# K and the normalised output transposed by DMAs instead of TensorE, with weight pieces and transposes ordered by waits

### Which function is being tuned?

```python
xn = _layernorm(x, axis=-1)                      # x: (8, 4096, 1024), one batch per core
q = phi(xn @ W_Q.T); k = phi(xn @ W_K.T); v = xn @ W_V.T     # 8 heads x 64
def step(carry, inp):                            # over the tokens
    S = g4 * S + jnp.einsum('bhi,bhj->bhij', kt, vt)
    z = g3 * z + kt
    num = jnp.einsum('bhij,bhi->bhj', S, qt)
    den = jnp.sum(z * qt, axis=-1, keepdims=True) + EPS
    return ((S, z), num / den)
gate = sigmoid(xn @ W_g_w.T + W_g_b)
s = (outputs * gate).reshape(b, t, H * DK) @ W_O.T
h = jnp.square(jax.nn.relu(xn @ W_fc.T)); y = h @ W_proj.T
# five steps of mem = 0.9 * mem + y - reset; spk = mem > 1; the mean of the spikes
x = x + s * silu(mean_of_spikes)
```

### What was edited?

K of a stage (KF, features by tokens) is transposed by DMAs into new tiles KT and KTL, one DMA for each 128 of the 512 features; k2 reads them instead of the PSUM bank. The normalised output YN of the chunks up to 27 is transposed by a DMA into YB, and VectorE gates it in place, one chunk later than before; the last four chunks keep the transpose on TensorE. The tiles KT lie in the room of the pj weights' first pieces, so 18 pieces (fc 0 to 15, pj 2 and 3) are asked for in the attention part, by the list ASKED: one in every second chunk, more in the last stage but one. GpSimd waits for the landing of a transpose before it asks for a piece, and SyncE waits for the landing of the piece before it starts that chunk's transposes.

```diff
--- before.py
+++ after.py
@@ -112,6 +112,9 @@
     QG = [sb(f"QG{i}", FH, BF16, a_vk) for i in range(2)]
     SB = sb("SB", 4 * 65, BF16, a_vk)
     SD = sb("SD", 4 * 65, F32, a_vk)
+
+    KT = [sb(f"KT{i}", 4 * FH, BF16, pj_region(2 * i, 2 * i + 2)) for i in range(2)]
+    KTL = sb("KTL", 4 * FH, BF16, pj_region(14, 16))
     XR[NS % 2] = XRF0 = sb("XRB", 8 * SW, BF16, pj_region(28, 32))
     a_t1, a_t2 = list(main), list(main)
     QF = [sb(f"QF{i}", 4 * SW, BF16, a_t1) for i in range(2)]
@@ -151,12 +154,14 @@
     d_xs = [sem(f"d_xs{i}") for i in range(2)]
     d_ys = [sem(f"d_ys{i}") for i in range(2)]
     d_xt = [sem(f"d_xt{i}") for i in range(2)]
+    d_kt = [sem(f"d_kt{i}") for i in range(4)]
+    d_yt = [sem(f"d_yt{i}") for i in range(2)]
     d_xl, d_yl = sem("d_xl"), sem("d_yl")
     d_xo = [sem(f"d_xo{i}") for i in range(3)]
     d_out = [sem(f"d_out{i}") for i in range(3)]
 
-    p_xt, p_kt, p_sc, p_ca, p_g, p_o, p_st, p_yt, p_lg = [
-        sem("p_" + n) for n in ("xt", "kt", "sc", "ca", "g", "o", "st", "yt", "lg")]
+    p_xt, p_sc, p_ca, p_g, p_o, p_st, p_yt, p_lg = [
+        sem("p_" + n) for n in ("xt", "sc", "ca", "g", "o", "st", "yt", "lg")]
     v_bn, v_xr, v_k2, v_at, v_qf, v_kf, v_dn, v_rc, v_yn, v_sb, v_yb, v_su, v_nl = [
         sem("v_" + n) for n in
         ("bn", "xr", "k2", "at", "qf", "kf", "dn", "rc", "yn", "sb", "yb", "su", "nl")]
@@ -234,6 +239,24 @@
 
         return (a_xn0, c + 1) if c < NX0 else (g_xn, c - NX0 + 1)
 
+    def ktok(s):
+        return KTL if s == NS - 1 else KT[s % 2]
+
+    def yturned(c):
+
+        return c < NCH - 4
+
+
+
+    EARLY = list(range(16)) + [18, 19]
+    ASKED = [0]
+    for k in range(4 * (NS - 1)):
+        ASKED.append(min(ASKED[-1] + ((1, 2, 1, 2)[k % 4] if k >= 4 * (NS - 2)
+                                      else (1, 0, 1, 0)[k % 4]), len(EARLY)))
+
+    def piece_sem(n):
+        return (d_fc + d_pj)[n]
+
     def fbank(f):
         return bank[gbank(NG + f)]
 
@@ -275,12 +298,6 @@
                 m = e.matmul(bank[gbank(g)], XR[s % 2][:, lo:lo + CH],
                              wv[:, dk * FH:(dk + 1) * FH], start=dk == 0, stop=dk == 7)
             m.then_inc(p_g, 1)
-
-        def ktr(c):
-            kf = tok(KF[c // 4 % 2], c, 4)
-            for k in range(4):
-                m = e.transpose(TB[:, k * P:(k + 1) * P], kf[:, k, :], identb)
-            m.then_inc(p_kt, 1)
 
         def scores(c):
             kf, qf = tok(KF[c // 4 % 2], c, 4), tok(QF[c // 4 % 2], c, 4)
@@ -466,9 +483,6 @@
                 if i == 0:
                     e.wait_ge(v_kf, 4 * s)
                 if ca:
-                    e.wait_ge(v_yb, ca)
-                ktr(ca)
-                if ca:
                     e.wait_ge(v_at, ca)
                 else:
                     e.wait_ge(a_th, 3)
@@ -488,9 +502,11 @@
                 outs(ca)
                 group("g")
                 e.wait_ge(v_yn, ca + 1)
+                e.wait_ge(v_k2, ca + 1)
                 state(ca)
-                e.wait_ge(v_k2, ca + 1)
-                ytr(ca)
+                if not yturned(ca):
+                    e.wait_ge(v_yb, ca)
+                    ytr(ca)
 
 
         for f in range(16, 32):
@@ -688,9 +704,15 @@
                 )._wait_ge(a_ex, n + 1).then_inc(pdone(n)[0], 1)
 
         def k2(c):
-            e.tensor_tensor(out=tiles(K2[c % 2], H, DKH), in0=tiles(TB, H, DKH),
+            s, lo = c // 4, c % 4 * FH
+            if c % 4 == 0:
+                for i in range(4):
+                    e.wait_ge(d_kt[i], 16 * (s + 1))
+            if c >= 2:
+                e.wait_ge(p_st, c - 1)
+            e.tensor_tensor(out=tiles(K2[c % 2], H, DKH), in0=tiles(ktok(s)[:, lo:lo + FH], H, DKH),
                             in1=KGC[:].unsqueeze(2).to_broadcast([P, H, DKH]), op=ALU.mult
-                            )._wait_ge(p_kt, c + 1).then_inc(v_k2, 1)
+                            ).then_inc(v_k2, 1)
 
         def att(c):
             e.tensor_tensor(out=AT[c % 2][:], in0=two[0][:], in1=DMASK[:], op=ALU.mult
@@ -698,6 +720,8 @@
 
         def norm(c):
             dn, rc = DN[c % 2][:], RC[c % 2][:]
+            if c >= 2 and yturned(c - 2):
+                e.wait_ge(d_yt[c % 2], 16 * (c // 2))
             e.tensor_scalar_add(out=dn.rearrange("p (r w) -> p r w", r=2).unsqueeze(3),
                                 in0=outs8[:, :, :, 64:65], scalar1=2.0 * EPS_AT
                                 )._wait_ge(p_o, c + 1).then_inc(v_dn, 1)
@@ -722,13 +746,19 @@
                                 op=ALU.add)._wait_ge(p_st, c + 1).then_inc(v_sb, 1)
 
         def ybm(c):
-            if c >= 2:
+
+            if yturned(c):
+                yt = tiles(YB[c % 2], 4)
+                e.wait_ge(d_yt[c % 2], 16 * (c // 2 + 1))
+            else:
+                yt = tiles(TB, 4)
+                e.wait_ge(p_yt, c - NCH + 5)
                 e.wait_ge(d_ys[c % 2], 16 * (c // 2))
             if c % 4 == 0:
                 e.wait_ge(a_th, c + 4)
             e.scalar_tensor_tensor(out=tiles(YB[c % 2], 4), in0=tok(TH[c // 4 % 2], c, 4),
-                                   scalar=1.0, in1=tiles(TB, 4), op0=ALU.add, op1=ALU.mult
-                                   )._wait_ge(p_yt, c + 1).then_inc(v_yb, 1)
+                                   scalar=1.0, in1=yt, op0=ALU.add, op1=ALU.mult
+                                   ).then_inc(v_yb, 1)
 
         def hmul(f):
             s, ft = f // 32, f % 32
@@ -821,12 +851,14 @@
         for s in range(1, NS + 1):
             for i in range(4):
                 ca = 4 * (s - 1) + i
-                k2(ca)
                 att(ca)
                 if s == NS:
                     hmul(4 * i)
                 elif s > 1:
                     phi(s, "q", i)
+                if ca and yturned(ca - 1):
+                    ybm(ca - 1)
+                k2(ca)
                 if s < NS:
                     phi(s, "k", i)
                 else:
@@ -835,7 +867,8 @@
                 if s == NS:
                     hmul(4 * i + 2)
                 sbd(ca)
-                ybm(ca)
+                if not yturned(ca):
+                    ybm(ca)
                 if s == NS:
                     hmul(4 * i + 3)
 
@@ -952,22 +985,29 @@
         e.wait_ge(a_tb, 21)
         qgm(0)
 
-        npiece = 0
         for s in range(1, NS):
             for i in range(4):
                 ca, cn = 4 * (s - 1) + i, 4 * (s + 1) + i + 1
                 sdm(ca)
-                if npiece < min(16, (ca + 1) * 2 // 3):
-                    fload(npiece)
-                    npiece += 1
                 qgm(ca + 1)
+                if ASKED[ca] < ASKED[ca + 1]:
+
+                    if 8 < cn <= NCH:
+                        e.wait_ge(d_xt[(cn - 1) % 2], 16 * ((cn - 9) // 2 + 1))
+                    elif ca:
+                        e.wait_ge(d_yt[(ca - 1) % 2], 16 * ((ca - 1) // 2 + 1))
+                for n in EARLY[ASKED[ca]:ASKED[ca + 1]]:
+                    fload(n)
                 if cn < NCH:
                     stats_mean(cn)
                     xnorm(cn)
-        for n in range(npiece, 20):
+
+        sdm(NCH - 4)
+        e.wait_ge(d_yt[(NCH - 5) % 2], 16 * ((NCH - 5) // 2 + 1))
+        for n in EARLY[ASKED[-1]:]:
             fload(n)
-
-        sdm(NCH - 4)
+        for j in range(2):
+            fload(16 + j)
         e.wait_ge(p_g, NG)
         for i in range(2):
             wload(wo, wo_d, i * 2048, (i + 1) * 2048, d_wt["wo"][i])
@@ -977,7 +1017,7 @@
         fload(16 + 5)
         sdm(NCH - 3)
         qgm(NCH - 2)
-        for j in range(6, 9):
+        for j in (6, 8):
             fload(16 + j)
         e.wait_ge(v_qf, NCH)
         e.wait_ge(v_kf, NCH)
@@ -986,6 +1026,7 @@
         qgm(NCH - 1)
         sdm(NCH - 1)
         e.wait_ge(v_yb, NCH)
+        fload(16 + 7)
         for j in range(10, 14):
             fload(16 + j)
         e.wait_ge(p_fc, 32)
@@ -1020,6 +1061,23 @@
                 for h in range(2):
                     e.wait_ge(d_xt[h], 16 * (2 * s - 2))
             e.dma_start(out=xr_s[s], in_=XR[s % 2][:]).then_inc(d_xs[s % 2], 16)
+
+        def kturn(s, i):
+
+            e.wait_ge(v_kf, 4 * s + i + 1)
+            if s >= 2 and i == 0:
+                e.wait_ge(v_k2, 4 * (s - 1))
+            e.dma_start_transpose(
+                out=ktok(s)[:].rearrange("p (c x) -> p c x", x=FH)[:, :, i * P:(i + 1) * P],
+                in_=KF[s % 2][:, i * SW:(i + 1) * SW]).then_inc(d_kt[i], 16)
+
+        def yturn(c):
+
+            e.wait_ge(v_yn, c + 1)
+            if c >= 2:
+                e.wait_ge(d_ys[c % 2], 16 * (c // 2))
+            e.dma_start_transpose(out=tiles(YB[c % 2], 4), in_=YN[c % 2][:]
+                                  ).then_inc(d_yt[c % 2], 16)
 
         def ystore(c):
             e.wait_ge(v_yb, c + 1)
@@ -1057,6 +1115,9 @@
         e.wait_ge(d_wt["wg"][0], 16)
         for c in range(4, 8):
             xload(c)
+        e.wait_ge(d_xb[3], 32)
+        for i in range(4):
```

(19 more changed lines are left out.)

### Where does the old version spend its time?

How to read it: one execution, slowest core, us unless ns; L and a number is a source line. 1 busy time by engine, 2 the same in 40 slices (tenths; PEclk the granted TensorE clock), 3 DMA queues, 4 the chain that set the end, 5 groups by cost and what they waited for, 6 DMA issues and landing times.

```text
span 1259.8 us, 18189 instructions; the slowest of 8 cores (1247.3 to 1259.8 us)
## 1 busy us (share of the span) xinstructions
PE 1223.6 (97%) x6690; PEld 584.5 (46%) x6690; DVE 685.3 (54%) x1085; ACT 378.0 (30%) x640; POOL 218.3 (17%) x295
## 2 busy tenths in 40 slices
PE   5888998999999999999999999999999999999997
PEld 4544554555544444444444444444444444444444
DVE  4465665666736544653465355536544654564366
ACT  4656665654220131023103301320131023003200
POOL 3244454533201100110010011001100110010011
PEclk9999999999999999999999999999999999999999
DMA  9788879763971201210221012012201220121011
GB/s 172 200 133 203 179 181 140 177 154 63 182 174 60 75 17 50 69 57 11 68 67 51 23 61 84 18 34 67 67 17 51 67 67 1 68 67 50 1 50 59
DMA packets 66376, 105.12 MB, mean 83 GB/s; under 512 B 29681, under 2 KB 38258, under 8 KB 64242
## 3 DMA queue, kind: packets, MB, share of 16 engines
q1 hardware_dynamic: 59808, 81.94, 22.8%
q0 software_dynamic: 6336, 22.02, 11.5%
q10 hardware_dynamic: 146, 0.00, 0.0%
HBM read 90.31 MB, written 29.36 MB: 95 GB/s over the span
## 4 chain that ended last, share of the span: by engine, by line
PE 91%; DMA 4%; DVE 2%; ACT 1%; issue 1%; POOL 1%; SPq 0%; DVEq 0%; ACTq 0%; POOLq 0%
PE pb L345 35%; PE pb L364 35%; PE pb L262 10%; PE pb L393 4%; PE pb L275 3%; DMA wg_sb<-wg 1%; DMA XRA<-XN 1%; DMA XB<-x_tok 1%; DMA XRB<-XN 1%; PE pb L290 1%; PE pb L311 1%; PE pb L322 1%; DVE bn L670 1%; PE pb L329 1%; PE pb L282 0%
## 5 line engine op out<-in xcount | busy, mean ns | idle before, releaser
L364 PE MATMUL pb<-pj_sb,HF 128*128 128x512 bf16 x2016 | 445.1, 379 | 0.0
L345 PE MATMUL pb<-XRF,fc_sb 128*128 128x512 bf16 x1792 | 387.9, 379 | 0.0
L364 PEld LDWEIGHTS pb<-pj_sb,HF 128*128 128x128 bf16 x2016 | 197.3, 98 | 237.9
L740 DVE TENSOR_TENSOR HF<-RL,pb 128x512 bf16<-128x512 bf16 x256 | 175.8, 687 | 232.4 <-ACT RL L581 232.4
L345 PEld LDWEIGHTS pb<-XRF,fc_sb 128*128 128x128 bf16 x1792 | 175.3, 98 | 211.4
L581 ACT ACTIVATE RL<-pb 128x512 bf16<-128x512 f32 x256 | 153.1, 598 | 322.5 <-PE pb L345 315.3
L997 POOL TENSOR_TENSOR OT<-OT,XO 128x512 f32<-128x512 f32 x63 | 79.7, 1265 | 802.2 <-DVE OT L770 802.2
L755 DVE SCALAR_TENSOR_TENSOR AC<-pb,AC 128x512 bf16<-128x512 f32 x252 | 173.9, 690 | 7.6
L586 ACT ACTIVATE TG<-AC 128x512 bf16<-128x512 bf16 x63 | 39.6, 629 | 427.1 <-DVE AC L755 427.1
L751 DVE TENSOR_SCALAR AC<-pb 128x512 bf16<-128x512 f32 x63 | 43.5, 691 | 156.0 <-PE pb L364 156.0
L393 PE MATMUL pb<-wo_sb,YBF 128*128 128x512 bf16 x256 | 65.5, 379 | 0.0
(11 more groups left out here) (95 smaller groups left out, 846.5 us busy)
## 6 DMA issues: line engine op xcount, KB each, us to landing
XB<-x_tok SPq DMA_DIRECT2D x32, 512.0 KB, 7.1
XO<-x_tok SPq DMA_DIRECT2D x64, 256.0 KB, 3.2
out<-OT SPq DMA_DIRECT2D x63, 256.0 KB, 2.2
fc_sb<-fc POOLq DMA_DIRECT2D x16, 512.0 KB, 7.7
pj_sb<-pj POOLq DMA_DIRECT2D x16, 512.0 KB, 15.7
XRF<-xr_s SPq DMA_DIRECT2D x7, 1024.0 KB, 4.8
xr_s<-XRB SPq DMA_DIRECT2D x4, 1024.0 KB, 8.6
xr_s<-XRA SPq DMA_DIRECT2D x4, 1024.0 KB, 7.5
```

The lines of the kernel that those rows point to most:

```text
L345: m = e.matmul(fbank(f), fc[:, (ft * 8 + dk) * P:(ft * 8 + dk + 1) * P], xr[:, dk * SW:(dk + 1) * SW], start=dk == 0, stop=dk == 7)
L364: m = e.matmul(bank[3 + n % 3], HF[:, ft * SW + t * CH:ft * SW + (t + 1) * CH], pj[:, ft * D + d * FH:ft * D + (d + 1) * FH], start=ft == ...
L740: e.tensor_tensor(out=HF[:, ft * SW:(ft + 1) * SW], in0=RL[f % 2][:], in1=fbank(f), op=ALU.mult)._wait_ge(a_rf, f + 1).then_inc(v_h, 1)
```

### How fast was the old version?

| | |
|---|---|
| median of 3 runs | 1263.1 us (1260.88 to 1391.58) |
| the profiled execution | 1261.35 us, span 1259.8 us |
| spans of the eight cores | 1247.3 to 1259.8 us |
| busy, of the span | PE 97%, PEld 46%, DVE 54%, ACT 30%, POOL 17% |
| DMA queues | q1 (started by SyncE) 81.94 MB, 22.8% of 16 engines; q0 (by GpSimd) 22.02 MB, 11.5% |
| K transposes (L282), output transposes (L329) | 128 of each on PE, 219 and 218 ns median |
| PE waits in the attention part (60 to 360 us) | 6.0 us for a transposed input, 3.3 us for YN, 2.0 us for QF, each once |

### What was predicted before the run?

TensorE was taken as the bound up to about 340 us; removing 16.7 us of transposes would give about 1246 us, but late landings eat more than half, so most likely 1256 us, range 1243 to 1300 us.

### Faster or slower?

The edit cost 4.6% of the run time.

The changed kernel takes 1318.9 us (median), the kernel before 1262.0 us beside it: a ratio of 1.0458, 95% interval 1.0424 to 1.0492, slower by some 57 us. In some executions the cores of a die run at a lower granted clock and the time is longer: the medians named here are over all executions, the ratios and the single times over those outside that state.

What follows compares the result with a forecast made beforehand.

Steps and rivals of the forecast that it cites:

- The gain of the removed transposes: In the first part, up to about 340 us: K and output transposes leaving TensorE take 16.7 us off the path.
- The step that failed: Every second chunk, transposed output comes about when VectorE asks or a little later, eating over half of the 16.7 us.
- the way to the other side: Piece, then two chunks' transposes waited in turn: about 19 us instead of 15.7, 14 pairs, 1292 us; chance of slower 0.25.
- The room of the DMA engines: DMA engines busy 82% from 110 to 160 us, so only about 1 us left in a chunk of 7.86.

### Why was the prediction wrong?

The main cause of the measured loss of 57 us: SyncE's wait for a piece puts the transposed output, which VectorE needs one chunk later, behind a weight piece of 8 us, and GpSimd's wait puts the next piece behind the transposes. Together they close a loop that is longer than TensorE's work on the same two chunks. With both waits taken out the kernel took 1273.5 and 1274.4 us instead of 1318.9; with SyncE's alone out it took 1286.1 us, with GpSimd's alone out 1299.1. With the loads of x cut to a sixteenth from chunk 8 on, the changed kernel took 1298.3 us, and 1262.0 with both waits out as well: the waits cost 36 to 45 us, most of the loss. The loop can be read off the chain of work of the changed kernel, 178 to 224 us (start, us, what):

```profile
177.94 8.47 DMA fc_sb<-fc
...
186.54 1.17 SPq L1070
...
187.87 2.37 DMA YB<-YN
...
190.94 0.68 DVE K L713
191.62 0.61 DVE KF L701
...
192.30 1.17 SPq L1070
...
193.63 1.18 SPq L1079
...
195.01 3.73 DMA XRA<-XN
...
199.27 8.61 DMA fc_sb<-fc
...
208.05 1.17 SPq L1070
...
209.71 2.96 DMA YB<-YN
...
218.55 4.47 DMA XRA<-XN
...
223.56 7.45 DMA fc_sb<-fc
```

The piece lands, SyncE starts the K transpose (L1070) and the output transpose, VectorE gates it and makes the next K, SyncE starts that chunk's transposes, the input's lands, and only then is the next piece asked for: 199.27 - 177.94 = 21.3 us and 223.56 - 199.27 = 24.3 us for two chunks, of which TensorE's own work needs 2 x 7.96 = 15.9 us. TensorE is not in the chain in this stretch. It is no exception: from 86.67 to 281.07 us TensorE's timeline has nine pairs of chunks, 21.6 us each on average.

Point by point:

- The gain of the removed transposes was forecast as 0.55 us a chunk, 16.7 us in all. A chunk without a wait measures 7.96 us after 8.41, so 0.45 us and some 14 us in all. This held, a little large.
- The step that failed: the transposed output was to come "about when VectorE asks for it, or a little later" in every second chunk, and to eat more than half of the gain. VectorE waited for it 20 times, 68.7 us in all and up to 7.2 us, and TensorE 58.4 us for the YN behind it, three and a half times the whole forecast gain. The latencies of a piece and a transpose were read rightly from the rows before (7.9 and 4.5 us; 7.8 and 2.4 to 3.3 after) and were laid end to end only for the way to the other side, not for the forecast: a loop has no slack in which a late landing is made up.
- The way to the other side, to a slower kernel, was the right mechanism and was named: waits in turn, 19 us for two chunks, 1292 us. It was mis-sized. Two pairs read from the chain took 21.3 and 24.3 us, and two terms were missing. VectorE's gating and its next K and KF stand in the loop, some 2 us (190.24 to 192.30 us in the chain). The other is the clock. After a wait of 6.61 us the next eight matmuls took 3.62 us instead of 1.89; the ten groups of eight that stand behind waits of 2.30 to 6.61 us took 14 us more than at full speed, while those behind waits of up to 1.90 us took the usual 1.89. The mean granted clock of the slowest core fell from 0.993 to 0.973, which is at most 0.020 x 1320 = 26 us. The sum agrees: the span grew by 60.2 us; TensorE's waits from 60 to 400 us grew from 11.3 to 62.1, which is 51; less 14 gained makes 37; some 23 us are left, which the clock can hold. Seen from the other side it is the same sum: TensorE's busy time grew by 8.8 us although 14 us of work had gone. No run separates that term.
- The room of the DMA engines was forecast as the limit (about 1 us left in a chunk), from a stretch of 50 us with a share of 0.82; from 110 to 310 us the share was 0.71. In the changed kernel it was not: the share from 110 to 310 us was 0.70, since the engines stood idle in the waits. It became one once the waits were out: share 0.94, transposed outputs after 3.8 us by the median instead of 2.4, and 1273.5 and 1274.4 us, still some 15 us over the 1259 of the kernel before. With less x to load as well, the time went back to that of the kernel before, without a gain: 9 to 23 us of wait for YN stayed. Why they stayed is open; the order of SyncE's and VectorE's instructions, which the change moved too, was not tried by itself.
- The output's transpose, not K's, closes the repeated loop: with the outputs transposed on TensorE again and both waits kept, the repeated waits for YN were gone. That kernel took 1289.4 us for another reason, one wait of 26.5 us where the last K transpose stood behind pj pieces and landed 19.5 us after its issue.

The matmuls at half speed: from 351.0 to 354.5 us the granted clock is 0.50 of full speed, 1.2 instead of 2.4 GHz, after TensorE had stood still for 6.61 us. The Trainium skill, "TensorE: Matmul & The Clock Gate", section "Loop structure matters more than you think", has a loop with a long DMA wait before each matmul as the one in which the engine's clock falls; the trace agrees, with 3.62 us for a group of 1.89 behind that wait, which here is for VectorE and through it for a DMA.

### What carries over to other kernels?

Before work moves from a busy engine to DMAs, follow what the moved result waits for in its queue and who waits for it, and lay those latencies end to end: where a landing releases an issue whose landing releases the first kind again, the loop has a period of its own, and it is paid whenever it is longer than the compute beside it, here with the DMA engines 0.60 busy as with 0.70. A wait that holds two kinds of transfers apart belongs on transfers that have slack, not in front of one that VectorE needs in the next chunk; the K transposes alone, behind the same waits, held TensorE up by 0.3 us at most until several pieces were asked for at once. And a long stop of TensorE costs more than its length: behind stops of 2.30 to 6.61 us the next eight matmuls took 2.60 to 3.62 us instead of 1.89.

### What did the runs show of the hardware that was not expected?

The packets of the same transfers took longer when they ran beside one another: SyncE's queue moved 89.81 MB both times, and its packets took 24.0% of 16 engines over 1320.0 us with the waits (317 us) and 27.3% over 1272.8 us without them (347 us). An output transpose of 128 KB landed after 2.4 us by the median, and 5.5 at most on the eight cores, when held apart from the pieces; with both waits out it landed after 3.6 to 4.2 us by the median, and one took 16.8 us. Holding them apart did keep the landings short; here it cost more than it gave.
